# Five products of zeros on TensorE in the first microseconds of a four-layer decoder kernel

## The edit

GpSimd clears the tile bias_tok (128 x 3 x 128 float32, which receives the rows of some biases much later) as its first piece. TensorE multiplies 128 columns of these zeros as weights with all 384 columns, three times ahead of "fold k p" (piece "warm 0") and twice between "fold k p" and the first "k0" (piece "warm 1"). The products go to a bank that nothing reads. All other pieces keep their order; their numbers in PLACES move up by two to three, and STEPS gains an entry for each of the two new pieces.

```diff
 PLACES = {
+    "warm zeros": "0",
+    "warm 0": "1",
+    "warm 1": "13",
...
-    "fold k p": "10",
+    "fold k p": "12",
...
-    "k0": "13 19 37 63",
+    "k0": "16 22 40 66",
...
 STEPS = {
+    "warm 0": "13",
+    "warm 1": "9",
...
                         .then_inc(*tick("act", ("free", (0, name)), *names))
                 return emit
 
+            def pool_warm(pool):
+
+                pool.memset(bias_tok[:], 0.0).then_inc(*tick("pool", ("warm zeros",)))
+            put(G, "warm zeros", "pool", 0.4, pool_warm)
+
+            def pe_warm(pe, name, products):
+
+                pe.wait_ge(*done("warm zeros"))
+                b = claim(pe, (0, name))
+                for _ in range(products):
+                    ins = pe.matmul(b[:, 0:3 * D], bias_tok[:, 0, :], bias_tok[:].rearrange("p n d -> p (n d)"), start=True, stop=True)
+                ins.then_inc(*tick("pe", ("free", (0, name))))
+            put(G, "warm 0", "pe", 3.9, lambda pe: pe_warm(pe, "warm 0", 3), (0, "warm zeros"), takes=[(("warm 0",), 1)], gives=[("warm 0",)])
+            put(G, "warm 1", "pe", 1.28, lambda pe: pe_warm(pe, "warm 1", 2), (0, "warm 0"), takes=[(("warm 1",), 1)], gives=[("warm 1",)])
+
             put(G, "fold k p", "pe", 0.8, pe_fold("fk", [(foldT[1], foldT[0], 0, D)], ["fold k"], ""), (0, "load konst"), takes=[(("fk",), 1)])
             put(G, "fold k", "act", 0.2, act_fold("fk", w0k[:], 0, ("keys folded",)), (0, "fold k p"), gives=[("fk",)])
```

More of the change, by code:

```diff
@@ L39 @@
 PLACES = {
[L40 to L49, removed]
-    "fold k p": "10",
-    "fold k": "11",
-    "load h0": "12",
-    "k0": "13 19 37 63",
[L54 to L280, removed]
-    "exp02x": "736 769 860 847",
-    "mix2x": "748 771 868 864",
@@ L283 @@
-    "rec2x": "754 782 872 865",
-    "oT2x": "756 784 873 870",
-    "p2x": "763 788 875 871",
-    "x2x": "764 798 876 874",
-    "st2m": "773 801 880 882",
-    "rstd2m": "774 804 883 886",
-    "ap2m": "777 807 884 892",
-    "nT2m": "780 812 888 893",
-    "xn2m": "785 814 891 897",
-    "f02m": "792 818 896 904",
-    "f12m": "794 821 899 906",
-    "h02m": "805 824 900 908",
-    "h12m": "811 829 902 914",
-    "y2m": "817 844 909 924",
-    "gt2m": "820 850 912 930",
-    "bk2": "823 853 915 933",
@@ L299 @@
-    "x2": "827 856 920 936",
-    "st3a": "835 861 921 937",
-    "rstd3a": "837 863 928 943",
-    "ap3a": "840 867 929 947",
-    "nT3a": "845 869 932 950",
-    "xn3a": "849 878 939 952",
-    "k3s": "854 887 940 957",
-    "q3s": "858 905 948 964",
-    "kT3s": "859 894 951 959",
-    "qT3s": "866 907 956 971",
-    "km3s": "877 895 953 968",
-    "kp3s": "879 911 958 970",
-    "sa3s": "881 917 972 1005",
-    "s3s": "885 918 973 1009",
-    "qm3s": "889 910 965 980",
-    "v3s": "890 935 946 966",
@@ L315 @@
-    "max13s": "898 925 975 1011",
-    "max03s": "901 926 977 1014",
-    "parts3s": "903 931 985 1019",
-    "tp3s": "913 938 990 1024",
-    "tops3s": "916 955 993 1027",
-    "vb3s": "919 949 962 981",
-    "k3x": "986 922 1002 1067",
-    "qp3s": "923 945 991 1000",
-    "sT3s": "927 961 995 1022",
-    "less3s": "934 963 997 1030",
-    "kT3x": "992 941 1008 1095",
-    "exp03s": "942 969 1007 1035",
-    "exp13s": "944 974 1004 1032",
-    "mix3s": "954 976 1013 1042",
-    "rec3s": "960 982 1023 1049",
@@ L330 @@
-    "oT3s": "967 984 1025 1050",
-    "p3s": "978 987 1028 1065",
-    "v3x": "979 1055 1033 1122",
-    "x3s": "983 989 1034 1066",
-    "st3b": "988 1006 1040 1068",
-    "rstd3b": "994 1012 1044 1078",
-    "km3x": "996 1036 1010 1101",
-    "kp3x": "1015 998 1020 1106",
-    "vb3x": "999 1069 1043 1131",
-    "ap3b": "1001 1018 1048 1087",
-    "nT3b": "1003 1021 1053 1088",
-    "xn3b": "1016 1026 1054 1091",
-    "q3x": "1017 1031 1059 1097",
-    "qT3x": "1029 1038 1062 1104",
-    "sa3x": "1037 1046 1071 1110",
@@ L345 @@
-    "qp3x": "1039 1079 1080 1116",
-    "s3x": "1041 1052 1072 1112",
-    "max03x": "1045 1060 1074 1117",
-    "max13x": "1047 1061 1082 1115",
-    "parts3x": "1051 1073 1089 1119",
-    "qm3x": "1056 1077 1076 1121",
-    "tp3x": "1057 1084 1094 1124",
-    "tops3x": "1058 1085 1098 1128",
-    "sT3x": "1063 1090 1099 1129",
-    "less3x": "1064 1092 1103 1130",
-    "exp13x": "1070 1100 1108 1137",
-    "exp03x": "1075 1093 1111 1135",
-    "mix3x": "1081 1107 1118 1143",
-    "rec3x": "1083 1125 1123 1146",
@@ L359 @@
-    "oT3x": "1086 1126 1127 1148",
-    "p3x": "1096 1132 1133 1154",
-    "x3x": "1102 1134 1139 1155",
-    "st3m": "1105 1138 1141 1157",
-    "rstd3m": "1109 1140 1142 1159",
-    "ap3m": "1113 1144 1145 1165",
-    "nT3m": "1114 1150 1153 1166",
-    "xn3m": "1120 1152 1158 1168",
-    "f13m": "1136 1161 1167 1170",
-    "b3m": "1147 1156 1149 1175",
-    "f03m": "1151 1160 1164 1171",
-    "h03m": "1162 1172 1178 1182",
-    "h13m": "1163 1173 1177 1180",
-    "y3m": "1169 1174 1179 1184",
@@ L373 @@
-    "x3": "1176 1181 1183 1186",
-    "store": "1185 1188 1187 1189",
+    "warm zeros": "0",
+    "warm 0": "1",
+    "warm 1": "13",
+    "load x0": "2",
+    "load konst": "3",
+    "load cT0": "4",
+    "load x1": "5",
+    "st0": "6 17 32 62",
+    "load h1": "7",
+    "rstd0": "8 25 71 65",
+    "load x2": "9",
+    "ap0": "10 29 74 70",
+    "load h2": "11",
+    "fold k p": "12",
+    "fold k": "14",
+    "load h0": "15",
+    "k0": "16 22 40 66",
+    "zero": "18 56 87 33",
+    "nT0": "19 30 76 77",
@@ new lines @@
+    "kT0": "20 36 61 67",
+    "xn0": "21 38 80 84",
+    "s0": "23 43 90 88",
+    "fold v p1": "24",
+    "load fold e": "26",
+    "sub0": "27 50 92 94",
+    "blank": "28",
+    "picks": "31",
+    "exp0": "34 55 95 101",
+    "fold v p0": "35",
+    "probs0": "37 64 99 107",
+    "pairs": "39",
+    "silu cond": "41",
+    "turn0": "42 69 110 111",
+    "route p": "44",
+    "load x3": "45",
+    "pd0": "46 73 114 118",
+    "tab0 p": "47",
+    "evid0": "48 75 152 135",
+    "fold v": "49",
@@ new lines @@
+    "fold e p1": "51",
+    "ev0": "52 85 157 144",
+    "route": "53",
+    "lg0": "54 97 183 148",
+    "load L1a": "57",
+    "load mask": "58",
+    "tab0": "59",
+    "load mask cols": "60",
+    "h1": "63 109 174 146",
+    "h0": "68 93 160 149",
+    "h3": "72 116 246 188",
+    "pre1": "78 112 202 161",
+    "silu1": "79 121 227 178",
+    "pre0": "81 100 199 163",
+    "fold e p0": "82",
+    "rsub0": "83 106 186 156",
+    "h2": "86 96 197 166",
+    "rexp0": "89 125 201 162",
+    "route0": "91 126 208 168",
@@ new lines @@
+    "fold e": "98",
+    "load L1b": "102",
+    "tr0": "103 134 217 170",
+    "silu0": "105 104 207 169",
+    "pre3": "108 140 257 205",
+    "pr0": "113 145 224 181",
+    "load L2a": "115",
+    "e0": "117 133 252 190",
+    "tab1 p": "119",
+    "half": "120",
+    "pre2": "122 123 209 194",
+    "load L2b": "124",
+    "load L3a": "127",
+    "silu2": "128 136 251 211",
+    "g0": "129 153 221 192",
+    "tab1": "130",
+    "silu3": "131 142 262 212",
+    "load L3b": "132",
+    "e1": "137 164 263 213",
@@ new lines @@
+    "tanh0": "138 172 238 218",
+    "spread0": "139 171 232 206",
+    "r0": "141 176 260 214",
+    "e2": "143 165 272 219",
+    "r1": "147 177 266 229",
+    "mask": "150",
+    "r2": "151 179 273 236",
+    "passed p": "154",
+    "gate0": "155 175 259 230",
+    "gt0": "158 182 275 239",
+    "bk0": "159 184 286 244",
+    "x0": "167 189 289 249",
+    "st1a": "173 193 293 254",
+    "rstd1a": "180 195 307 265",
+    "ap1a": "185 203 310 268",
+    "nT1a": "187 204 320 283",
+    "xn1a": "191 223 334 288",
@@ new lines @@
+    "k1s": "196 225 339 296",
+    "zq": "198 210 355 255",
+    "q1s": "200 242 347 297",
+    "kT1s": "215 231 344 299",
+    "km1s": "216 233 358 309",
+    "passed": "220",
+    "kp1s": "222 269 346 306",
+    "qT1s": "226 253 364 300",
+    "sa1s": "228 276 375 322",
+    "s1s": "234 277 376 324",
+    "v1s": "235 237 373 314",
+    "max11s": "240 280 382 327",
+    "tab2 p": "241",
+    "vb1s": "243 258 379 319",
+    "max01s": "245 282 378 330",
+    "qp1s": "247 279 389 326",
+    "parts1s": "248 291 390 348",
@@ new lines @@
+    "tp1s": "250 298 398 349",
+    "qm1s": "256 284 404 337",
+    "tops1s": "261 303 401 361",
+    "tab2": "264",
+    "sT1s": "267 302 412 366",
+    "less1s": "270 304 413 368",
+    "exp11s": "271 311 422 372",
+    "k1x": "274 287 393 369",
+    "exp01s": "278 316 415 371",
+    "kT1x": "281 290 395 374",
+    "km1x": "285 295 479 396",
+    "mix1s": "292 328 426 380",
+    "rec1s": "294 335 435 385",
+    "kp1x": "301 350 495 411",
+    "oT1s": "305 336 443 399",
+    "rows2 p": "308",
@@ new lines @@
+    "p1s": "312 340 449 400",
+    "v1x": "313 331 500 418",
+    "rows2": "315",
+    "gt1s": "317 351 450 403",
+    "bk1s": "318 352 452 406",
+    "x1s": "321 353 458 407",
+    "st1b": "323 362 459 408",
+    "rstd1b": "325 367 461 419",
+    "ap1b": "329 386 477 424",
+    "nT1b": "332 387 487 425",
+    "rows0 p": "333",
+    "xn1b": "338 392 489 429",
```

(201 more changed lines are left out.)

## The computation

```python
x = _L0_xcond_ref(x, cond, ctx, ...)   # attention, then:
    h = silu(einsum('btc,ecr->bter', combined, e_w1) + e_b1)     # combined = x, evidence, cond
    expert_out = einsum('bter,erh->bteh', h, e_w2) + e_b2
    routed = sum(expert_out * router_probs[..., None], axis=-2)
    x = x + sigmoid(silu(combined @ gate_w1 + gate_b1) @ gate_w2 + gate_b2) * (routed @ out_w + out_b)
x = _L1_xcond_ref(x, cond, ctx, mask, ...)   # adaLN self attention, masked cross attention, MLP
x = _L2_xcond_ref(x, cond, ctx, ...)
x = _L3_xcond_ref(x, cond, ctx, ...)         # with rotary positions
```

## The kernel as it stood

| what | value |
|---|---|
| median of 3 executions | 322.77 us (322.15 to 356.33) |
| profiled execution, its own time | 323.07 us |
| its span, slowest core (core 6) | 321.3 us |
| spans of cores 0 to 7 | 318.9, 318.2, 317.6, 316.7, 318.0, 316.1, 321.3, 315.8 us |
| TensorE busy | 295.2 us (92%), 5988 instructions |
| ScalarE, VectorE, GpSimd busy | 234.1, 217.2, 134.3 us |
| chain that ended last, by engine | PE 62%, DVE 16%, ACT 13%, issue 3%, POOL 3%, DMA 2% |
| mean granted TensorE clock, cores 0 to 7 | 0.995 to 1.000 |

### One profiled run, no edit

How to read it: one execution, slowest core, us unless ns; L and a number is a source line. 1 busy time by engine, 2 the same in 40 slices (tenths; PEclk the granted TensorE clock), 3 DMA queues, 4 the chain that set the end, 5 groups by cost and what they waited for, 6 DMA issues and landing times.

```text
span 321.3 us, 14169 instructions; the slowest of 8 cores (315.8 to 321.3 us)
## 1 busy us (share of the span) xinstructions
PE 295.2 (92%) x5988; PEld 224.5 (70%) x5988; DVE 217.2 (68%) x646; ACT 234.1 (73%) x570; POOL 134.3 (42%) x167
## 2 busy tenths in 40 slices
PE   2999999999998998999998978999899989889996
PEld 1598888887776767777776556787576666556786
DVE  2444667888676486557747583578889999997521
ACT  2568846867886699988998665798696666566792
POOL 6600000362686536226337972461060696445100
PEclk9999999999999999989999999999999999999999
DMA  7997120220000000000000100000000000000001
GB/s 149 306 327 244 50 49 4 57 75 20 20 19 21 12 21 2 13 6 27 6 12 23 33 18 5 18 10 9 14 18 3 29 18 29 4 21 21 3 18 49
DMA packets 9398, 14.37 MB, mean 45 GB/s; under 512 B 2140, under 2 KB 7032, under 8 KB 9336
## 3 DMA queue, kind: packets, MB, share of 16 engines
q1 hardware_dynamic: 9336, 13.47, 14.1%
HBM read 9.78 MB, written 0.54 MB: 32 GB/s over the span
## 4 chain that ended last, share of the span: by engine, by line
PE 62%; DVE 16%; ACT 13%; issue 3%; POOL 3%; DMA 2%; SPq 0%; DVEq 0%; ACTq 0%; POOLq 0%
PE pair L932 11%; PE pair L909 10%; PE pair L1029 6%; PE pair L961 6%; DVE mx L1235 5%; PE pair L1036 5%; PE pair L1002 4%; ACT wide L1159 3%; PE pair L1050 3%; PE pair L943 3%; PE pair L1111 2%; PE pair L1046 2%; ACT wide L1650 2%; PE pair L1688 1%; DMA early<-in_early_dram 1%
## 5 line engine op out<-in xcount | busy, mean ns | idle before, releaser
L1235 DVE TENSOR_REDUCE mx<-pair 128x16 f32<-128x1024 f32 x48 | 56.4, 1217 | 12.3 <-PE pair L961 8.3
L1209 POOL TENSOR_SCALAR wide<-qT,early 128x256 f32<-128x256 f32 x48 | 44.1, 928 | 23.3 <-ACT qT L1060 16.2
L1152 ACT ACTIVATE wide<-pair 128x1024 f32<-128x1024 f32 x40 | 39.6, 1020 | 11.4 <-PE pair L1014 11.3
L1220 POOL TENSOR_SCALAR km<-kT,early 128x256 f32<-128x256 f32 x24 | 22.0, 930 | 59.1 <-DVE kT L1182 27.2
L1121 ACT ACTIVATE xn<-pair,table 128x64 f32<-128x64 f32 x112 | 36.0, 410 | 9.6 <-PE pair L1111 9.5
L1286 DVE TENSOR_TENSOR early<-pair,early 128x256 f32<-128x256 f32 x40 | 16.8, 421 | 25.8 <-PE pair L924 10.6
L961 PE MATMUL pair<-km,qT 32*64 32x256 f32 x768 | 27.7, 386 | 3.6 <-ACT rstd L1082 1.1
L1029 PEld LDWEIGHTS pair<-wide,vb 128*32 128x32 f32 x1536 | 24.2, 112 | 8.9 <-issue 4.2
L1029 PE MATMUL pair<-wide,vb 128*32 128x64 f32 x1536 | 28.4, 224 | 2.0 <-issue 1.3
L1093 DVE TENSOR_SCALAR wide<-early,mv,rstd 128x128 f32<-128x128 f32 x56 | 19.8, 442 | 12.6 <-ACT rstd L1084 12.4
L1101 POOL TENSOR_SCALAR wide<-early,mv,rstd 128x128 f32<-128x128 f32 x24 | 19.4, 815 | 20.9 <-ACT rstd L1084 20.9
(11 more groups left out here) (163 smaller groups left out, 657.5 us busy)
## 6 DMA issues: line engine op xcount, KB each, us to landing
layer<-in_layer_dram SPq DMA_DIRECT2D x3, 896.0 KB, 16.9
layer<-in_layer_dram SPq DMA_DIRECT2D x3, 512.0 KB, 17.5
wide<-qT SPq DMA_DIRECT2D x48, 32.0 KB, 1.9
early<-in_early_dram SPq DMA_DIRECT2D x3, 384.0 KB, 8.8
wide<-probs_by_expert SPq DMA_DIRECT2D x4, 256.0 KB, 3.1
km<-kT SPq DMA_DIRECT2D x24, 32.0 KB, 2.0
km<-kTx SPq DMA_DIRECT2D x24, 32.0 KB, 1.8
early<-in_early_dram SPq DMA_DIRECT2D x1, 578.0 KB, 10.6
```

Of the source, the lines that this page charges most:

```text
L1152: act.activation(G.sT[:, c * 1024:(c + 1) * 1024], two_banks(name)[:], ACT.Exp, scale=SCALE)\
L1209: pool.tensor_scalar(G.qm[:, j, :], G.qT[:], konst[:, K_OWN + j:K_OWN + j + 1], None, ALU.mult)\
L1220: pool.tensor_scalar(G.km[:, j, :], G.keys_of[tag[1]][:], konst[:, K_OWN + j:K_OWN + j + 1], None, ALU.mult)\
L1235: dve.tensor_reduce(G.mx[:, 0, 2 * c:2 * c + 2, :].rearrange("q r g -> q (r g)"), two_banks(name)[:].rearrange("q (g k) -> q g k", k=S), A ...
```

## Timing with the edit

Slower: a run takes 0.86% more time than it did.

| what | before | after |
|---|---|---|
| median of 11 executions each | 322.18 us | 324.61 us |
| ratio, 95% interval | | 1.0086 (1.0057 to 1.0115) |
| spans of cores 0 to 7, profiled execution | 315.8 to 321.3 us | 319.2, 318.7, 318.7, 320.6, 322.8, 320.1, 320.6, 322.3 us |
| mean granted clock of cores 0 to 7, profiled execution | 0.995 to 1.000 | 1.000, 1.000, 1.000, 0.995, 0.984, 0.995, 0.988, 0.989 |
| TensorE busy, slowest core (6 before, 4 after) | 295.2 us | 300.7 us |

What follows compares the result with a forecast made beforehand. Where the change acts, TensorE was taken to wait for weights, then bound the kernel. Savings of 0.9 + 0.8 + 0.2 + 0.4 = 2.3 us, cut by loads to about 1.7, became 322.8 - 1.4 = 321.4 us, range 320.0 to 322.9.

Steps and rivals of the forecast that it cites:

- The engine began at 1.2 GHz: At the kernel's start: TensorE begins at 1.2 GHz and reaches 2.4 GHz late, last on core 6, the slowest core.
- the loads would take back part: Product at 16.08 us: its load lands near 14.1 us, so at most 2.0 us sooner; later loads leave about 1.7 us.
- the sum: Whole kernel: 2.3 us less up to 16.08 us, about 1.7 us left behind the loads, then 322.8 - 1.4 = 321.4 us.
- From 10.86 us on, all should run at 2.4 GHz: TensorE from 10.86 us: all at full clock, the stretch to 16.08 us shrinking by about 2.3 us.
- the banks, picked anew: Whole kernel, in the rival only: the newly picked banks cost another half microsecond.
- The gain of the slowest core: Core 6, where full clock came last: time goes by it, 1.4 us less; cores at full speed by 12.9 us gain 0.3 to 1 us.
- The rival that was written down: Behind the fold: two products at half speed take 2.6 us, keys 1 us late, banks half a microsecond; 323.5 us, no chance given.

## Review

### Why the prediction was wrong

**Outcome.** Forecast were 321.4 us (320.0 to 322.9) and a small gain; measured were 324.61 us and 1.0086 times before. Two causes, of about the same size, turned the gain into a loss. The clock that the zeros had raised fell back to half for a time that cost five of the eight profiled cores 1.7 to 3.4 us: over the timed executions 57 of 80 cores had a mean clock under 0.998, where the kernel before, in a later session, had 38 of 184, and the mean span over all cores was 320.5 us, against 318.6 us of the cores that kept the clock. And the 22 instructions put ahead of TensorE's stream moved stalls in the rest of the kernel, which cost 1.6 to 1.8 us on cores with a full clock (measured with the zero products cut to 4 by 4), 0.9 us of it at one place near 255 us, on every core. What was left of the early gain is small and not resolved: the changed kernel's cores with a full clock span 318.6 us, and 318.9 us in another session with the zero products cut down, while two sessions differ by 0.7 us for the kernel before.

**What held.** The engine began at 1.2 GHz, and the first products had been at half speed. With the change the 450-column products took 1.02 and 0.92 us on core 6 instead of 1.87 and 1.71 us. The three zero products took 4.2 us and ended before the first weights were used; the two behind the fold took 1.46 us, and the keys behind them ended at 7.8 us instead of 8.3 us (core 6). Also right was that the loads would take back part: the gain was 1.1 us in the mean at 13.3 us and 0.4 us at 18.1 us, where the first fold of the experts waited for its load (0.27 us on core 4). On core 6 it was 1.3 us at 18.1 us, where 1.7 us had been forecast; the sum then took 1.4 us off the time without saying how that follows from 1.7. The Trainium skill, TensorE: Matmul & The Clock Gate, Part 1, says that half rate is the default state, that activity releases it and that the gate has only a half and a full rate. The trace agrees: the first products take half-speed times, and 0.50 is the granted clock all through the fall.

**The step that failed: "From 10.86 us on, all should run at 2.4 GHz".** It took a clock once raised for a clock kept. Between 13 and 18 us the engine does narrow products of 4 to 128 columns, in which weight loads run for 4.2 of 5 us (core 0), with short waits for loads. The faster start lengthened that stretch from 4.5 us to 4.7 to 5.2 us, since it now began earlier and had to wait for loads. On five of eight cores the clock then fell at 16 to 19 us, for up to 7 us, across products of 256 columns, which took 0.85 us instead of 0.43 us each. With four products of 384 columns of zeros put into the stretch 5 of 64 cores had a low clock, and no profiled core fell there; with two of them put into the wait near 9.5 us instead, 40 of 80 had. With all five of them, 2 of 64 had, and the time was 1.0003 times before (0.9969 to 1.0038), with the same early rise. So neither the early rise nor the chip's load as such brings the fall; it takes the thin stretch as well. That this kernel was level with the one before is in part luck, as its stalls came to lie better by 1.6 us between 170 and 190 us. The same skill page, section "HAM oscillation — how this bites in real kernels", tells how the clock falls in waits for DMA between short bursts; the kernel with filler in the thin stretch alone shows that too, with a granted clock of 0.50 from 12 to 14 us after 4 us in which core 5's engine was busy for 2.1 us and waited twice for a load. But the main fall here came with an engine busy almost or quite all of the time.

**The term that the sum put at nothing: the 22 instructions ahead.** The prediction had half a microsecond for "the banks, picked anew", in its rival only, and it named the wrong part. Only two banks changed hands. With the five products cut to 4 rows and 4 columns, and the banks of the kernel before, the kernel took 1.0057 times before (1.0026 to 1.0088), and cores with a full clock spanned 319.3 against 317.7 us. A stall of 0.59 us stood inside a projection near 256 us. With 13 instead of 22 instructions ahead the projection ran without it, and the loss between 247 and 265 us was 0.0 to 0.1 us on every core.

What the engine waits for can be read from the traces. Count TensorE's records in order (products, weight loads, waits). In the eight kernels, on all cores, 283 gaps of over 0.2 us in front of a product are put down to "issue"; 272 of them stand at places 256 records apart, to within one record. In front of each of these a packet of 16,384 bytes on an instruction queue had begun 2.2 to 3.1 us before the engine went on. Each trace has 48 such packets, as many as there are such places; the page of the changed kernel has them (queue, kind, packets, MB, share of the DMA engines), and one of these stalls in the kernel before, core 3, is longer than the one near 256 us:

```profile
q8 instruction: 48, 0.79, 1.0%
```

```profile
189.35 0.89 PE L1029 MATMUL pair<-wide,vb 128*32 128x64 f32 x49 [0.94 <-issue]
```

So TensorE waits for its next block of 256 instructions, and instructions put ahead shift which work stands at the edges of the blocks. The kernel itself says as much: the model that picks its banks has FETCH_STEPS = 256 and FETCH_TIME = 3.6 us. Worked out with that model, an estimate, the kernel ends 0.8 us later with 22 instructions ahead and 0.2 us later with 13, and no later with a fetch time of zero. The shift can help as well: cores with a full clock spanned 0.6 us less than before with 13 instructions ahead, and 0.6 us less with 30 (the latter with the early gain in it).

**The gain of the slowest core was over-read.** The prediction took the slowest core of the profile, core 6, to be slowest through its late clock rise. At 14.6 us it was 1.0 us behind the mean of the cores; at 313 us it was 3.5 us behind, and its granted clock was 0.83 between 140 and 150 us. Most of its lag came later and would have stayed. The rival that was written down, the two products behind the fold still at half speed and a time of 323.5 us, happened in part only: on core 4 they took 1.78 us instead of 1.46 us. That its time is nearer the measured one is luck.

**What stays open.** No run changed the fetch of instructions, and the stalls that the traces call "issue" don't sum to the whole price: per core they are 2.2 us in the kernel before and 2.5 to 2.8 us in the three kernels with 22 instructions ahead. What makes a fall frequent isn't shown either: no run varied the length of the thin stretch alone, and two cores fell in one without any wait or right behind it, at 18.2 and 19.5 us. Nor is it shown why some cores fell for about 3.5 us and others for 7 us. The sizes of the two causes rest on means over cores in three sessions, while the time is that of the slowest core: they add to about 3 us, with the early gain taken off and the falls that the kernel before has as well (0.4 us in the mean), and 2.8 us was measured.

### What to carry to other kernels

A raised clock has to be kept: before the start of a kernel is filled with dummy products, look at the stretch behind it for thin products and waits that will now last longer, and read the granted clock of every core over many executions, since a fall strikes some cores and not others. Instructions added at the head of a long unrolled stream can cost or save time even when their work is nothing, since they shift the edges of the blocks in which the stream is fetched: run them once with almost no work, so that their place in the stream is priced apart from what they do. A core that is slowest in one profile may be so for another reason than the one on view; follow one product through the kernel before crediting it with a gain.

### What the hardware showed that was not expected

- The granted clock fell to 0.50 at 19.5 us with TensorE busy 2.00 of 2.00 us from 14 us on (core 4 of the kernel with products of 4 by 4 zeros and the banks of before), in a stretch of products of 4 to 128 columns.
- Products of zeros count as activity: three of them, 4.2 us long, raised the clock on all eight cores by the time of the keys when two more followed. Without the two, the keys near 6.8 us took 1.19 us on core 0 (half speed) and 0.67 us on core 3.
- The granted clock reads 1.00 while the first products still take half-speed times (kernel before: 1.87 us for 450 columns, which take 1.02 us at full speed): there the durations tell the clock, and the granted clock doesn't.
- Nine instructions more or fewer at the head of TensorE's stream put in or took away 0.9 us near 255 us, on all eight cores alike (0.84 to 0.91 us in the changed kernel).
- TensorE stalls for up to 1.5 us (kernel before, cores 2 and 4) at edges 256 instructions apart (272 of 283 gaps of over 0.2 us put down to "issue"), each behind an instruction packet of 16,384 bytes that had begun 2.2 to 3.1 us before the engine went on.
